# A transformer layer on one core: transposes counted one by one, a second x taken up later, value projections of the last batch moved into its own steps, and a shorter last stage

### What does this kernel compute?

```python
xq, xk, xv = x @ wq.T, x @ wk.T, x @ wv.T          # per batch; rotary on xq, xk
scores = einsum('bqhd,bkhd->bhqk', xq, xk) * scale  # causal mask, softmax
x = layernorm(x + (probs @ xv) @ wo.T)
xf = x / 128
inter = silu(xf @ w_gate.T) * (xf @ w_up.T)
inter_q = trunc(clip(inter * 128, -128, 127))
down = inter_q @ w_down.T
x = layernorm(x + trunc(clip(down * 128, -128, 127)))
```

### What was edited?

Six things are edited.

1. Each transpose has its own semaphore `stk{o}{m}`. A first piece m waits for the two transposes that read its own part of `QS`; who needs a whole octet waits for its four.
2. At the start, x of batch 1 is split later: on ACT behind the second pieces 0 and 1, on DVE behind the third piece 2. Pieces stand nearer together.
3. The value projections of batch 3 go from steps 41 to 44 into steps 48 to 51. The key projections of batch 3 take 3 steps each instead of 2, and so does one output projection; the first four `yt` stand at steps 51 to 54, gate 0 a step later.
4. The value weights get tiles of their own (`WVH`, `WVL`), since the feed-forward weights take the place of the others earlier. The waits for reused memory follow.
5. The last stage: ACT takes magnitude and sign from PSUM at once, without the copy and DVE's clip; the upper and lower limits move into two combined DVE operations. PSUM banks rotate over three.
6. The last tile of the last stage is worked off in two halves of 256 columns.

```diff
-    if b + 1 < B:
+    if b + 2 < B:
         DENSE += [("proj", m, b + 1, m % 2, g + 1 + 2 * m, 2) for m in range(6 if b else 4)]
+    elif b + 1 < B:
+        DENSE += [("proj", m, b + 1, m % 2, g + at, n) for m, at, n in ((0, 1, 2), (1, 3, 2), (2, 5, 3), (3, 8, 3))]
     else:
-        DENSE += [("yt", 0, 0, 0, g, 1), ("yt", 1, 0, 1, g + 2, 1), ("yt", 2, 0, 0, g + 3, 1), ("yt", 3, 0, 1, g + 5, 1)]
-        DENSE += [("gate", 0, 0, 0, g + 7, 2), ("up", 0, 0, 1, g + 9, 2), ...
+        DENSE += [("proj", 4, b, 0, g, 2), ("proj", 5, b, 1, g + 2, 2)]
+        DENSE += [("yt", t, 0, t % 2, g + 3 + t, 1) for t in range(NTT // 2)]
+        DENSE += [("gate", 0, 0, 0, g + 8, 2), ("up", 0, 0, 1, g + 9, 2), ...
     if b:
-        DENSE += [("outp", 0, b - 1, 0, g + 13, 2)]
+        DENSE += [("outp", 0, b - 1, 0, g + 13, 2) if b != B - 2 else ("outp", 0, b - 1, 0, g + 12, 3)]
...
+DOWN = [(t, 0, C) for t in range(NTT - 1)] + [(NTT - 1, 0, C // 2), (NTT - 1, C // 2, C)]
...
             def first_piece(n, half, m):
                 for i in range(2):
-                    wait(act, f"stk{i}" if half else f"stk{2 + i}", 64 * (n + half))
+                    wait(act, f"stk{i}{m}" if half else f"stk{2 + i}{m}", 16 * (n + half))
...
             def load_gu(i, slot):
-                sp.wait_ge(S["vals"], NT * B)
+                sp.wait_ge(S["proj"], 4 * (B - 1))
+                sp.wait_ge(S["vals"], NT * (B - 1))
...
             def y_hi(t, at):
+                act.wait_ge(S["vals"], NT * B)
...
-                nc.scalar.activation(d_sb[:, r, :], bD[r][:, :], ACT.Copy, scale=128.0).then_inc(S["d_out"], 1)
-                act.wait_ge(S["o_clip"], t + 1)
-                nc.scalar.activation(d_a[:, r, :], d_c[:, r, :], ACT.Abs).then_inc(S["o_abs"], 1)
-                nc.scalar.activation(d_s[:, r, :], d_c[:, r, :], ACT.Sign).then_inc(S["o_sgn"], 1)
+                nc.scalar.activation(d_a[:, r, 0:n], down_bank(j)[:, 0:n], ACT.Abs, scale=128.0).then_inc(S["o_abs"], 1)
+                nc.scalar.activation(d_s[:, r, 0:n], down_bank(j)[:, 0:n], ACT.Sign).then_inc(S["o_sgn"], 1)
...
+                if t >= 1 and first == 0:
                     second_layernorm(t - 1)
```

More of the change, by code:

```diff
@@ L284, in _ @@
             for i in range(OCTS):
-                sp.wait_ge(S[f"stk{i}"], 64 * B)
+                for m in range(2 * NT):
+                    sp.wait_ge(S[f"stk{i}{m}"], 16 * B)
             load_wd(0, 0)
@@ L395, in w_hi @@
                 act.wait_ge(S[f"w_in{u}"], 16)
-                nc.scalar.activation(WQH[:, w, c:c + n, :] if w < 3 else WOH[:, c:c + n, :], w_raw[:, w, c:c + n, :], ACT.Copy).then_inc(S["w_hi"], 1)
+                nc.scalar.activation(weights(w)[0][:, c:c + n, :], w_raw[:, w, c:c + n, :], ACT.Copy).then_inc(S["w_hi"], 1)
             def x_hi_first(c):
@@ L480, in evacuate @@
                     for i in range(OCTS):
-                        act.wait_ge(S[f"stk{i}"], 64 * B)
+                        for m in range(2 * NT):
+                            act.wait_ge(S[f"stk{i}{m}"], 16 * B)
                     nc.scalar.activation(f_v[:, n, :], bank[at][:, :], ACT.Copy).then_inc(S["gu_out"], 1)
@@ L626, in w_lo @@
                 c = slice(c, c + n)
-                hi, lo = (WQH[:, w, c, :], WQL[:, w, c, :]) if w < 3 else (WOH[:, c, :], WOL[:, c, :])
+                hi, lo = (m[:, c, :] for m in weights(w))
                 nc.vector.tensor_tensor(lo, w_raw[:, w, c, :], hi.bitcast(F32), ALU.subtract).then_inc(S["w_lo"], 1)
@@ L845, in second_layernorm @@
                 nc.vector.tensor_scalar(o[:, r, :], z[:, r, :], mz[:, r, 0:1], mz[:, r, 3:4], ALU.subtract, ALU.mult).then_inc(S["z_out"], 1)
-            for t in range(NTT):
-                r = t % 2
-                clip(t)
-                if t >= 1:
+            for j, (t, first, end) in enumerate(DOWN):
+                r, k, n = j % 2, t % 2, end - first
+                halves, wholes, part = d_n[:, r, 0, 0:n], d_n[:, r, 1, 0:n], z[:, k, first:end]
+                if t >= 1 and first == 0:
@@ new lines, in _ @@
+                dve.wait_ge(S["o_half"], j + 1)
+                nc.vector.tensor_scalar(wholes, halves, TO_HALVES, TO_WHOLES, ALU.add, ALU.add).then_inc(S["o_whole"], 1)
+                dve.wait_ge(S["o_whole"], j + 1)
+                dve.wait_ge(S["o_sgn"], j + 1)
+                nc.vector.scalar_tensor_tensor(out=part, in0=wholes, scalar=FROM_WHOLES, in1=d_s[:, r, 0:n], op0=ALU.add, op1=ALU.mult).then_inc(S["o_cut"], 1)
+                dve.wait_ge(S["o_cut"], j + 1)
+                nc.vector.scalar_tensor_tensor(out=part, in0=part, scalar=127.0, in1=y_tile(t)[:, first:end], op0=ALU.min, op1=ALU.add).then_inc(S["o_sum"], 1)
@@ new lines, in _ @@
+                dve.wait_ge(S["o_sum"], j + 1)
+                nc.vector.bn_stats(sz[:, k, first * 2 // C, :], part).then_inc(S["z_st"], 1)
+                if end == C:
+                    dve.wait_ge(S["z_st"], j + 1)
+                    nc.vector.bn_aggr(mz[:, k, 0:2], sz[:, k, 0:2 if first else 1, :].rearrange("p a s -> p (a s)")).then_inc(S["z_mv"], 1)
+                    dve.wait_ge(S["z_mv"], t + 1)
+                    nc.vector.tensor_scalar(mz[:, k, 2:3], mz[:, k, 1:2], EPS, None, ALU.add).then_inc(S["z_var"], 1)
@@ L911, in dense @@
                     tok = slice(t * P, (t + 1) * P)
-                    last = product(dst[:, :], c, XH[m % 2][:, c, tok], XL[m % 2][:, c, tok], WQH[:, w, c, :], WQL[:, w, c, :])
+                    last = product(dst[:, :], c, XH[m % 2][:, c, tok], XL[m % 2][:, c, tok], weights(w)[0][:, c, :], weights(w)[1][:, c, :])
                     done = "proj" if w < 2 else "vals"
@@ L946, in scores @@
                 if j % 4 == 0:
-                    pe.wait_ge(S[f"stk{o}"], 64 * (b + 1))
+                    for m in range(2 * NT):
+                        pe.wait_ge(S[f"stk{o}{m}"], 16 * (b + 1))
                 for half in range(2):
```

89 lines of the change are left out of this document (42 added, 47 removed).

### What did one profiled run look like?

One profiled execution on the slowest core, in us unless ns is written; L12 is line 12 of the kernel. 1 busy time (PEld: TensorE's weight loads), 2 busy tenths in 40 slices (PEclk: granted clock), 3 DMA queues, 4 the chain that ended last, 5 costly groups with the idle time before them and its releaser, 6 DMA issues.

```text
span 391.3 us, 7178 instructions
## 1 busy us (share of the span) xinstructions
PE 362.6 (93%) x2436; PEld 278.2 (71%) x2436; DVE 265.9 (68%) x929; ACT 210.1 (54%) x393; POOL 105.1 (27%) x111
## 2 busy tenths in 40 slices
PE   7998687999999999967999998999999999999990
PEld 4886555777767777745777776888888888878880
DVE  4756867687679867778556548866555655458885
ACT  4793667674948667475553553464344433333331
POOL 4021114230434221272321301334322233111111
PEclk9999898999999999975999999999999999999997
DMA  7949767679491955916920220014022210001111
GB/s 262 347 96 176 128 103 135 95 105 180 55 169 23 138 135 97 222 29 111 263 63 8 83 87 2 27 36 153 0 80 80 81 27 27 2 1 54 55 54 54
DMA packets 79841, 37.59 MB, mean 96 GB/s; under 512 B 68672, under 2 KB 72896, under 8 KB 79808
## 3 DMA queue, kind: packets, MB, share of 16 engines
q1 hardware_dynamic: 76928, 35.08, 40.2%
q10 hardware_dynamic: 2880, 2.10, 2.6%
HBM read 17.24 MB, written 2.10 MB: 49 GB/s over the span
## 4 chain that ended last, share of the span: by engine, by line
PE 65%; DMA 7%; ACT 6%; DVE 6%; issue 6%; SPq 5%; POOL 4%; ACTq 0%; POOLq 0%; DVEq 0%
PE bank L870 6%; PE bank L986 5%; PE s_pair L870 5%; PE bank L872 5%; PE bank L871 4%; PE s_pair L871 4%; PE s_pair L872 4%; PE st_pair L870 4%; PE st_pair L871 4%; PE st_pair L872 4%; PE bank L1085 4%; PE bank L1086 4%; SPq L248 4%; DMA QT<-QS 3%; PE st_pair L969 3%
## 5 line engine op out<-in xcount | busy, mean ns | idle before, releaser
L451 ACT ACTIVATE PTS<-st_pair 128x384 f32<-128x384 f32 x128 | 57.6, 489 | 35.3 <-PE st_pair L972 30.3
L659 DVE CUSTOM_DVE_ANT_0 SM<-s_pair,K 128x128 bf16<-128x128 f32 (+1 forms) x172 | 52.5, 352 | 23.2 <-PE s_pair L954 23.0
L331 POOL TENSOR_TENSOR RQ<-RQ,QS 128x256 f32<-128x256 f32 x32 | 22.2, 693 | 98.3 <-ACT QS L428 98.2
L316 POOL TENSOR_TENSOR GL<-gu_raw,GH 128x1024 fp32r<-128x1024 f32 x11 | 26.9, 2447 | 70.0 <-ACT GH L487 70.0
L573 ACT ACTIVATE f_a<-f_c 128x512 f32<-128x512 f32 x22 | 13.9, 632 | 57.0 <-DVE f_c L798 57.0
L969 PE MATMUL st_pair<-identb,maskb 128*128 128x256 bf16 x128 | 36.3, 284 | 8.0 <-ACT PTS L451 6.9
L870 PE MATMUL bank<-WQH,XH 128*128 128x512 f32 x80 | 36.1, 451 | 1.5 <-DVE WQL L628 1.5
L1085 PE MATMUL bank<-DH,IQ 128*128 128x512 f32 x88 | 34.4, 390 | 0.2 <-POOL DL L321 0.2
L428 ACT ACTIVATE QS<-RQ 128x768 bf16<-128x768 f32 x32 | 27.0, 849 | 13.6 <-DMA QT<-QS 13.5
L1086 PE MATMUL bank<-DL,IQ 128*128 128x512 f32 x88 | 34.2, 389 | 0.0
L659 DVE CUSTOM_DVE_ANT_0 SM<-bank,K 128x128 bf16<-128x128 f32 x84 | 26.4, 352 | 9.6 <-PE bank L954 9.6
(11 more groups left out here) (135 smaller groups left out, 914.4 us busy)
## 6 DMA issues: line engine op xcount, KB each, us to landing
gu_raw<-wgu SPq DMA_DIRECT2D x11, 512.0 KB, 3.8
w_raw<-wqkvo SPq DMA_DIRECT2D x6, 512.0 KB, 10.2
wd_raw<-wd SPq DMA_DIRECT2D x11, 256.0 KB, 3.2
RES<-x SPq DMA_DIRECT2D x4, 512.0 KB, 4.4
out<-o SPq DMA_DIRECT2D x8, 256.0 KB, 2.0
XR<-xT SPq DMA_DIRECT2D x3, 512.0 KB, 4.5
w_raw<-wqkvo ACTq DMA_DIRECT2D x4, 256.0 KB, 5.4
QT<-QS SPq DMA_TRANSPOSE x64, 3.9
```

The costliest lines, as they stand in the source:

```text
L316: nc.gpsimd.tensor_tensor(GL[:, slot, :], gu_raw[:, raw, :], GH[:, slot, :].bitcast(F32), ALU.subtract).then_inc(S["gu_lo"], 1)
L451: nc.scalar.activation(PTS[:, (2 * p + half) % R_PTS, :], st_pair[:, half, 0:SW], ACT.Exp, scale=-1.0).then_inc(S["pr"], 1)
L659: last = nc.vector.tensor_tensor_reduce(out=SM[:, (2 * p + half) % 3, cols], in0=bS[(2 * p + half) % 3][:, cols], in1=above, scale=1.0, sc ...
```

### How fast was the old version?

| what | us |
|---|---|
| median of 3 runs | 392.27 (390.8 to 392.5) |
| the profiled execution | 393.1 |
| its span, first to last instruction | 391.3 |
| PE busy | 362.6 (93%) |
| DVE, ACT, POOL busy | 265.9, 210.1, 105.1 |

### What was expected?

PE bounds full stretches; elsewhere PE idles behind ACT's exponentials and transpose waits, with lower clock. Terms -3.9 - 0.4 - 2.6 - 5.0 - 0.2 = -12.1: 393.1 to 381.0, 380.2 against the median; range 375.5 to 385.5.

### Faster or slower?

New time over old: 0.9836, so faster.

The changed kernel takes 385.26 us in the median (384.74 to 385.9, 4 runs) where the kernel before took 391.8 beside it: a ratio of 0.9836, interval 0.9807 to 0.9864. That is 6.5 us faster, at about half the forecast gain of 12.1 us, and inside the range 375.5 to 385.5 by only 0.2 us. The profiled execution took 385.31 us with a span of 383.5, against 393.1 and 391.3, so stages compared between the two profiles add up to 7.8 us; 1.3 us of that belong to a profiled execution of before that was longer than its median.

The account below looks back on a forecast made before the run.

Parts of the forecast that it names:

- Batch 0, -3.9: Start of the kernel: own semaphores and later x free first pieces sooner; net -3.9 us, bounds -1.5 and -5.5.
- ACT carries the gain to step 16: Batch 0: ACT, with 21.54 us of work mostly in steps 4, 5 and 9 to 14, keeps the gain until step 16.
- its bound of -5.5: Batch 0's largest gain, -5.5 us, if the lower clock of this stretch goes too.
- Steps 37 to 44, -2.6: 21 matmuls fewer: 1.7 us gained in steps 37 to 40, 0.9 in 41 to 44 with ACT the bound.
- Steps 45 to 54, -5.0: Steps 45 to 47 gain 0.7 us; 48 to 54 gain 4.3, moved value projections lying under DVE's 19.7 us of work.
- Gate 0 moves from step 55 to 57, the sum over both unchanged: Steps 55 to 57: moving gate 0 later costs nothing overall; forecast 0.
- Last stage, -0.2: Tail: last rounding starts 1.1 us earlier, ten operations in place of five cost 0.9; bounds -1.1 and +1.0.
- The lower clock through the filled stage: Rival, steps 48 to 54: PE falls idle early, the clock stays low until step 55; slower, 398 us, chance 0.04.
- this rival: Steps 48 to 54 become DVE's and POOL's, collisions losing some 3.5 of the 4.3 us; 383.7 us, chance 0.17.
- the one without a gain at the start: Rival, batch 0: sine products, row maxima's DMA and XL1's delay leave -0.5 instead of -3.9; 383.6 us, chance 0.07.
- The rival in which everything slides: ACT's excess of steps 41 to 44 taken up in 45 to 47, filled stage at PE's 19.4; 376.5 us, chance 0.17.

Follow-up runs that it names:

- the run with the values back: Changed kernel with batch 3's value projections back in steps 41 to 44, using the dense-work list of the kernel before; 384.51 us, ratio 0.9809.
- the run with octet-wide waits: Changed kernel, but a first piece again waits for all eight transposes of the two octets before; 391.65 us, ratio 1.0013.
- the later weight split: Changed kernel with one gate and up weight split moved from step 49 to 53; 385.05 us, ratio 0.984.

### Why was the prediction half right?

The direction and the main cause were right, the size was not. That the time lies in the range is in part luck: steps 17 to 44 and the last stage gave 1.5 us more than forecast, without which it would have come out above.

*Own semaphores: right, and more than it was given credit for.* The mechanism (a first piece held by transposes that it does not need) is shown from both sides: without the edit nothing is gained, with it alone as much as with all. In batch 0 the first piece that stood until 36.94 starts at 31.79 (32.0 predicted), the next one waits 0.48 us, and the pieces are done at 39.92 (39.9 predicted); PE's wait for the row maxima ends at 44.83 (44.4), octet 2 keeps step 8 for 0.88 us (0.5), and XL1 keeps PE for 0.97 (1.0).

```profile
31.79 0.83 ACT L443 ACTIVATE QS<-RQ 128x768 bf16<-128x768 f32 x1
33.11 0.84 ACT L443 ACTIVATE QS<-RQ 128x768 bf16<-128x768 f32 x1 [0.48 <-DMA QT<-QS]
...
39.29 0.63 ACT L448 ACTIVATE QS<-RQ 128x512 bf16<-128x512 f32 x1 [0.27 <-POOL RQ L346]
```

*Batch 0, -3.9: the step that failed is "ACT carries the gain to step 16".* The gain is 2.9 us at step 7 and 2.0 at step 8, behind the wait for octet 2, then 3.0 at step 14, 2.7 at step 16 (3.8 by the predicted 64.4) and 1.8 at step 17. The terms that the prediction names (3.4 and 1.03, less 0.5 for octet 2 and 0.4 for XL1) also make 3.5 and not 3.9. Steps 14 to 16 took 9.48 us instead of 8.20. Before:

```profile
62.10:70.30 8.20, 6.40 (x72) 4.25 (x69) 5.93 (x34) 5.63 (x12) 3.69 (x3) 0.79 1.00 144
```
```profile
64.00 0.28 PE L969 MATMUL st_pair<-identb,maskb 128*128 128x256 bf16 x1 [1.41 <-ACT PTS L451]
```

PE is idle there for 1.80 us in both kernels, behind the same exponentials, and runs 72 matmuls in both. Its busy time grew from 6.40 to 7.68 us, at a clock of 0.64 instead of 0.79: in these two profiles the whole 1.3 us is the lower clock. It is no single case: in six other profiles with the same batch 0 the clock there is 0.60 to 0.64 (9.15 to 10.76 us), in a seventh 0.82 (9.28, with 1.12 us of waiting for transposes). Why it stayed low for longer than before is open. The full clock does not give all of it back either: it is shown that this stretch can take 7.57 us then, and also 8.87, held by the row maxima's DMA. The prediction had the clock only as a gain (in its bound of -5.5).

*Steps 37 to 44, -2.6: they gave -3.2, by two misses that offset each other.* Steps 37 to 40 gained 0.70 us by the earlier trace rows instead of 1.7: with nine matmuls gone, PE waits 0.94 us for an octet in step 40, a wait that neither the kernel before nor the run with the values back has. Steps 41 to 44 gained 2.49 instead of 0.9. ACT is full from step 42 to 44, as said (7.10 of 7.11 us), but PE has no idle time there (7.09), so ACT did not hold it up. PE's next wait comes in step 45, for DVE:

```profile
134.06 0.22 PE L973 MATMUL bank<-QT 96*128 96x128 bf16 x1 [0.94 <-DMA QT<-QS]
...
146.82 0.27 PE L959 MATMUL bank<-identb,MP 128*72 128x128 bf16 x2 [0.76 <-DVE OTT L695]
```
```profile
138.45:145.56 7.11, 7.09 (x79) 4.79 (x78) 5.33 (x30) 7.10 (x15) 3.34 (x5) 1.00 0.32 88
```

*Steps 45 to 54, -5.0: they gave -3.3, and for another reason.* The sum took the largest of three engines' busy times in steps 48 to 54 and laid the moved matmuls under it. The stage did come out near it (21.35 us against 20.9), but by luck: DVE, whose 19.7 us were to be the longest, has 18.40, and PE 19.77. The run with the values back took 20.75 for the same steps with 24 matmuls fewer, and the run with octet-wide waits 24.66 with the moved matmuls. So all of the gain there is the semaphores', and the move itself costs 0.6 there and 0.6 in steps 45 to 47, where it had been given a gain of 0.7.

*"Gate 0 moves from step 55 to 57, the sum over both unchanged": the step that cost most, 2.2 us.* Step 56 begins when octet 2's transposes have landed, in both kernels: PE resumes at 178.82 in the changed kernel and at 179.32 in the run with the values back, each with the wait just ended. Busy times do not show this chain (rotation, pieces, transpose, scores). Work that PE can do in step 55 without waiting is hidden behind it. Before, half a gate product was: 6 matmuls, 1.38 us at 0.23 a matmul. Now it stands behind the wait: steps 56 and 57 take 7.07 us, where they take 5.73 in the kernel before and 5.72 in the run with the values back. The rest is step 55 itself, 3.23 us against 2.41 and 2.87. Put back into step 55, the half brought steps 56 and 57 down to 5.75 and 5.76 us, but made step 55 4.21 and 5.08 us long, since it had to wait for y's split. The row maxima's DMA, issued at 172.69, adds little to this: without its wait octet 2's took 1.76 of the 2.00 us.

```profile
172.69 0.59 ACTq L459 DMA_DIRECT2D QT<-MT  x1
```
```profile
179.32 0.22 PE L970 MATMUL s_pair<-QT 96*128 96x128 bf16 x1 [0.37 <-DMA QT<-QS]
```

*Last stage, -0.2: right in its working, -0.65.* The sizes held: a 256-wide rounding takes 0.28 us (0.29 estimated), a 256-wide combined operation 0.43 (0.42), and the normalisation of tile 6 did stand in front of the first half. The 0.65 includes what the split costs, 0.5: the edit without the split would have been worth 1.15, against the 1.1 of the prediction.

*The rivals.* The lower clock through the filled stage did not come (1.00 there). DVE did not become its bound either: 18.40 us of 21.35, less than before the change. Single combines still lost to POOL: one of 0.65 us beside a POOL operation from 166.42 to 167.17, ending with it, and one of 0.17 where POOL stood idle:

```profile
166.54 0.65 DVE L688 SCALAR_TENSOR_TENSOR MP<-nb,MP 128x16 bf16<-128x16 f32 x1
...
177.40 0.17 DVE L688 SCALAR_TENSOR_TENSOR MP<-nb,MP 128x16 bf16<-128x16 f32 x1
```
```profile
166.42 0.75 POOL L361 TENSOR_TENSOR OL<-ON,OH 128x256 fp32r<-128x256 f32 x1
```

The Trainium skill's page "SBUF — State Buffer" (section "SBUF: two separate sides"), by which one of the two holds the shared ports for a whole instruction, agrees with these rows. But the denser stage did not pay the 3.5 us that this rival made of it. The times of this rival (383.7) and of the one without a gain at the start (383.6) lie nearer to the measured time than the forecast, yet neither came about: the start gave 3.0 us up to step 14. The rival in which everything slides was half right: the excess of steps 41 to 44 did move into steps 45 to 47, which grew by 0.6 us with 4.77 us of ACT's work against 3.96 (the terms of this rival make 376.7, not 376.5).

### What carries over to other kernels?

When an overwrite waits for readers, count each reader by itself: a shared count makes it wait for the slowest of transfers that it does not touch, and everything in that engine's queue waits with it. Before filling a gap with moved work, follow the chain that ends the gap (here pieces, transposes, scores) to the step where it is waited for, and ask which work lies over that wait today: moving work in can push exactly that cover out. Adding up busy times tells how short a stage could be; two runs, one part undone and that part alone, tell whose the gain is.

### What was not expected of the hardware?

A small DMA takes longer when a transpose is issued with it. The row maxima's DMA of 172.69 let PE go at 177.58 and landed after 4.8 us; a transpose was issued 0.02 us behind it and another at 174.28 (SP's row). Two runs with the same order, the one with the early x and the one with gate 0 alone put back, have 4.5 us. With the later weight split a transpose was issued 0.5 us ahead of it and it took 3.3 us; with the values back, where the next transpose came 0.8 us behind, 3.0. The cause was not tested.

```profile
172.71 3.36 SPq L261 DMA_TRANSPOSE QT<-QS  x2
```

With a last tile in two halves PE also needs longer for the same columns: a 256-wide matmul follows the one before it by 0.12 us, so 44 take 5.28 where 22 of 512 take 4.98 (0.227 each), as these rows of the changed kernel and of the run with one piece show:

```profile
374.84 0.28 PE L1106 MATMUL s_pair<-DH,IQ 128*128 128x256 f32 x1
374.96 0.28 PE L1107 MATMUL s_pair<-DL,IQ 128*128 128x256 f32 x1
```
```profile
373.52 0.39 PE L1107 MATMUL bank<-DL,IQ 128*128 128x512 f32 x1
373.75 0.39 PE L1106 MATMUL bank<-DH,IQ 128*128 128x512 f32 x1
```
